# A decoder layer on one core: the weights' units made one by one, the heads' products split in two and turned in alternate banks, and a new order of every engine ahead of the walk

## The chip, the core and the metric

The kernel runs on one core of a Trainium2 chip. The time is device microseconds of the whole execution, the median of several runs; a profiled execution is one more run, whose trace is read below. A core has five engines with a list of instructions each: TensorE (PE), VectorE (DVE), ScalarE (ACT), GpSimd (POOL) and SyncE (SP), which here issues the DMAs. Each works through its list in order, and they wait for each other by semaphores alone. The page shows the loading of weights into PE as PEld.

## The reference

Input is x (4 batches of 512 tokens, width 512). Three residual parts follow each other, each on a layer norm of its input; only the first is touched by the change:

```
q  = rmsnorm(x @ w_qa, q_norm_w) @ w_qb          # 512 -> 384 -> 16 heads x (128 + 64)
kv = x @ w_kva                                   # 128 latents + 64 rotary columns
k_nope, v = rmsnorm(kv_c, kv_norm_w) @ w_kvb     # 128 -> 16 heads x (128 + 128)
q_rope, k_rope turned by cos and sin
out = softmax(causal(q k^T / sqrt(192))) v       # per head
x = x + out @ w_o                                # 16 x 128 -> 512
x = x + quantised_gated_mlp(layernorm(x))        # int8-like linear layers
x = x + mixture_of_experts(layernorm(x))         # 8 experts, the best 2 of each token
```

## The kernel before

Products in full precision are made of 16-bit pieces: a number becomes a high and a low fp16 part, and three of the four partial products are summed in PSUM (TRI). For that each weight is first divided by its largest magnitude, its unit. The largest value of each partition comes from DVE (`largest`), the maximum over partitions from POOL (`partition_all_reduce`, lines 1152 and 1157), its inverse and what hangs on it from DVE (`units_of_latents`, `units_of_heads`).

The attention absorbs weights. For each of 16 heads, ahead of everything else, w_qb and the key half of w_kvb are multiplied to one matrix (the query product) and the value half and w_o to another (the output product). A head is made so: PE turns five 128x128 blocks into PSUM (`transpose_head`, lines 1834 and 1836, banks 0 and 1); ACT writes the high parts (`split_head`, 1194 and 1196), DVE the low parts (1449 and 1453); for w_o ACT writes the high part (`split_out`, 1204) and POOL the low one (1146 and 1148); PE multiplies (`multiply_head`, 1846 into bank 2 and 1853 into bank 3); ACT and DVE take high and low parts of the two products out of PSUM (`head_products`, 1211 and 1214, 1463 and 1466). There are two buffers for a head's parts, and one pair of banks for turning.

Beside it stand the 16 tiles of 128 tokens, each with statistics and row norm (`prep_ln`, `prep_xn`, with a power of -0.5 on POOL, `prep_rstd`, line 1093), high and low part, a turn, the first projection (`prep_mm`, line 1871), the norm of the latents (`prep_norm`, line 1097, on POOL) and another turn. Tiles 0 to 3 are made ahead; they are turned by PE and copied out of PSUM by DVE and ACT (`prep_te`, `prep_out`). Later tiles are turned by DMA.

Then comes the walk over 32 pairs of heads and batches (`walk`, `pair`), whose first scores on PE are line 1937, and then the two other parts of the layer. The walk's order is written out by hand in `pair` on each engine. Ahead of it the order on each engine is that in which the code calls the helpers: for DVE from line 1716 on, for PE from `prep_t(0, Q_BANK)` on, and a loop over heads with conditions on h that sprinkle the tiles' steps among them. SP loads the weights in one DMA each, in the order w_qa, w_kva, x, the two norms, w_kvb, the rotary tables, w_qb, w_o.

Of the kernel before, what the change touches and what calls it, by code (L numbers as in the profile page):

```python
# [17 lines left out]
B, L, D = 4, 512, 512  # L18
P = 128
# [16 lines left out]
def decoder_layer(nc, x, fside, ctxw, w_qa, q_norm_w, w_qb, w_kva, kv_norm_w, w_kvb, w_o,  # L36
# [16 lines left out]
    with es:  # L53
# [5 lines left out]
        scal = es.enter_context(nc.sbuf_tensor("scal", [P, 40], fp32))  # L59
# [14 lines left out]
        amaxq = scal[:, 31:34]  # L74
# [65 lines left out]

        SO = arena[:, early_free:early_free + H * D]
# [7 lines left out]
        HO = take(2 * 2 * D, fp16)  # L149
        HBT = take(2 * 2 * QC * P, fp16)  # L150
        HKT = take(2 * 2 * 2 * P, fp16)
# [5 lines left out]
        wa_in, wb_in, wk_in, wo_in, nw_in = (sem(n) for n in ("wa_in", "wb_in", "wk_in", "wo_in", "nw_in"))  # L157
# [118 lines left out]

        def rows_turned(eng, n):

            if n < TB:
                eng.wait_ge(xn_te, n + 1)  # L280
            else:
                eng.wait_ge(xn_in, 16 * (n - TB + 1))

        def latents_turned(eng, n):

            if n < TB:
                eng.wait_ge(ct_te, n + 1)
            else:
                eng.wait_ge(ct_in, 16 * (n - TB + 1))

        def keys_turned(eng, n):

            if n < TB:
                eng.wait_ge(kr_te, n + 1)
            else:
                eng.wait_ge(kr_in, 16 * (n - TB + 1))
# [690 lines left out]
        def _(sp):  # L987
            def load_xa(b):
# [10 lines left out]
            sp.dma_start(qnw, q_norm_w.rearrange("(c p) -> p c", p=P), allow_slow_non_contiguous=True).then_inc(nw_in, 16)  # L999
            sp.dma_start(knw, kv_norm_w.rearrange("(c p) -> p c", p=P), allow_slow_non_contiguous=True).then_inc(nw_in, 16)  # L1000
            sp.dma_start(SK, w_kvb).then_inc(wk_in, 16)
# [3 lines left out]
            sp.dma_start(SB.rearrange("p (c n) -> p c n", c=QC),  # L1005
                         w_qb.rearrange("(c p) n -> p c n", p=P)).then_inc(wb_in, 16)
            sp.dma_start(SO.rearrange("p (h n) -> p h n", h=H),
                         w_o.rearrange("(h p) n -> p h n", p=P)).then_inc(wo_in, 16)
# [43 lines left out]
            load_xt(TB)  # L1052
            turn_rows(TB)
# [21 lines left out]
        def _(pool):  # L1075
# [23 lines left out]
            def rope_sin(i):  # L1099

                pool.wait_ge(r_swap, i + 1)
                pool.tensor_tensor(RSW, RSW, SINT, ALU.mult).then_inc(r_sin, 1)  # L1102
# [39 lines left out]
            def split_out(h, hp):  # L1142

                pool.wait_ge(ho_hi, h + 1)
                o, w = hp * 1024, HOF[:, hp * D:(hp + 1) * D]
# [3 lines left out]

            prep_rstd(0)  # L1150
            pool.wait_ge(amax_done, 1)
            pool.partition_all_reduce(amx[:, 0:3], amax[:, 0:3], P, RMAX).then_inc(amax_all, 1)
            prep_rstd(1)
            prep_norm(0)
            prep_norm(1)
            pool.wait_ge(amax_done, 2)
            pool.partition_all_reduce(amx[:, 3:5], amax[:, 3:5], P, RMAX).then_inc(amax_all, 1)
            pool.wait_ge(units, 2)
            for h in range(H):
                split_out(h, h & 1)  # L1160
                if h == 1:
                    prep_rstd(2)
                if h == 2:
                    prep_rstd(3)
                if h == 5:
                    prep_norm(2)
                if h == 9:
                    prep_norm(3)
                    prep_rstd(TB)
            pool.wait_ge(tab_made, 2)  # L1170
            rope_sin(0)
            rope_sum(0)
            rope_split(0, 0)
# [5 lines left out]
        def _(act):  # L1179
            act.preload_act_table_set("exp_and_others")  # L1180
            def split_rope(k):

                src = SB.rearrange("p (c h n) -> p c h n", c=QC, h=H)[:, :, 8 * k:8 * k + 8, DN:DN + DR]
# [5 lines left out]
            def split_head(h, hp):  # L1189

                if h >= 2:
                    act.wait_ge(hw_o, h - 1)
                act.wait_ge(hw_t, h + 1)
                act.activation(HBT[:, hp * 768:hp * 768 + 384], banks[0][:, 0:384], ACT.Copy, scale=ainv[:, 3:4])
                for kv in range(2):
                    last = act.activation(HKT[:, hp * 512 + kv * 256:hp * 512 + kv * 256 + P],
                                          banks[1][:, kv * P:(kv + 1) * P], ACT.Copy, scale=ainv[:, 1 + kv:2 + kv])
                last.then_inc(hw_hi, 1)

            def split_out(h, hp):  # L1200

                if not (h < 2):
                    act.wait_ge(hw_o, h - 1)
                act.activation(HO[:, hp * 1024:hp * 1024 + D], at(SO, h * D, D), ACT.Copy,
                               scale=ainv[:, 4:5]).then_inc(ho_hi, 1)

            def head_products(h, hp):
# [4 lines left out]
                               ACT.Copy).then_inc(hw_qh, 1)  # L1212
                act.wait_ge(hw_o, h + 1)
                act.activation(wo(0, h), banks[3][:, :], ACT.Copy).then_inc(hw_oh, 1)

            def prep_hi(n):
                act.wait_ge(xn_made, n + 1)
                if 0 < n <= TB:
                    act.wait_ge(xn_t, n)
                elif n > TB:  # L1220
                    act.wait_ge(xn_in, 16 * (n - TB))
# [115 lines left out]
            def norm_weights(c):  # L1337

                act.wait_ge(wb_in, 16)
                act.wait_ge(nw_in, 32)  # L1340
                w = SB[:, c * 3072:(c + 1) * 3072]
                act.activation(w, w, ACT.Copy, scale=qnw[:, c:c + 1]).then_inc(normed, 1)

            prep_hi(0)
            act.wait_ge(units, 1)
            act.activation(WA[:, 0:DC * AW], SA, ACT.Copy, scale=ainv[:, 0:1]).then_inc(wa_hi, 1)
            prep_te(0, Q_BANK)
            prep_hi(1)
            norm_weights(0)
            act.wait_ge(tab_t, 1)  # L1350
            act.activation(COST, banks[0][:, :], ACT.Copy).then_inc(tab_made, 1)
            act.activation(SINT, banks[1][:, :], ACT.Copy).then_inc(tab_made, 1)
            prep_squares(0)
            prep_te(1, Q_BANK)
            norm_weights(1)
            prep_scale(0)
            prep_cn(0, 0, 0)
            norm_weights(2)
            prep_squares(1)
            prep_scale(1)  # L1360
            prep_cn(1, 0, 1)
            act.wait_ge(units, 2)
            split_head(0, 0)
            split_out(0, 0)
            split_head(1, 1)
            split_out(1, 1)
            prep_hi(2)
            for h in range(H):
                hp = h & 1
                head_products(h, hp)  # L1370
                if h + 2 < H:
                    split_head(h + 2, hp)
                    split_out(h + 2, hp)
                n = 2 if h < 6 else 3
                if h in (0, 7):
                    split_rope(h // 7)
                if h in (1, 5):
                    prep_te(2 + h // 5, Q_BANK)
                if h in (2, 6):
                    prep_squares(n)  # L1380
                if h == 3:
                    prep_hi(3)
# [735 lines left out]
```

## Time and profile before

| | us |
|---|---|
| three runs: median (lowest to highest) | 1153.63 (1151.76 to 1155.04) |
| the profiled execution | 1153.1 |
| its span, first to last instruction | 1151.3 |
| PE busy in the span | 960.8 (83%) |
| DVE busy | 960.7 (83%) |
| ACT busy | 646.9 (56%) |
| POOL busy | 248.7 (22%) |

The span is what the instructions cover; the execution's own time is 1.8 us longer. Busy shares are means over stages that differ: of the 40 slices of the page, 28.8 us each, PE fills 90% or more of the tenth to the twenty-ninth, and less than 80% of each of the first seven. The stages are best read apart. All times in the rows below are from the start of the span; line numbers are those of the kernel before.

### The profile page before, as it was taken

What the parts mean: (1) busy time and instruction counts of PE and PEld (TensorE: products, weight loads), DVE (VectorE), ACT (ScalarE), POOL (GpSimd) and SP (SyncE); (2) the same over time, 40 slices, a digit from 0 to 9 for tenths busy, and PEclk for the clock granted to TensorE, in tenths of its full rate; (3) what the DMA queues carried; (4) which work ended last, traced back from release to release, by engine and by line L of the source; (5) the groups of instructions that cost most, each with busy time, mean ns of one, the idle gap of its engine ahead of it and who ended that gap; (6) DMA issues with size and microseconds to landing.
All of it is one profiled execution on the core that took longest, in us unless ns stands there. A gap on an engine that the chain in (4) does not pass through costs nothing.

```text
span 1151.3 us, 17911 instructions
## 1 busy us (share of the span) xinstructions
PE 960.8 (83%) x5622; PEld 548.8 (48%) x5640; DVE 960.7 (83%) x2901; ACT 646.9 (56%) x1437; POOL 248.7 (22%) x268
## 2 busy tenths in 40 slices
PE   0447567889999999999999999999978566659997
PEld 0234334455555555555555555555535355434554
DVE  4767749999989988989989999988968888857886
ACT  1446656766557556656656657565514674754342
POOL 1035632212112112112112212121100123221221
PEclk9758779999999999999999999999989887768999
DMA  9300004444434436444446334335364430002333
GB/s 350 147 1 1 10 3 89 85 84 80 94 71 82 89 72 158 83 79 84 84 79 156 72 69 70 70 83 122 69 211 127 130 110 1 1 0 37 79 88 92
DMA packets 247662, 98.20 MB, mean 85 GB/s; under 512 B 221832, under 2 KB 233096, under 8 KB 247056
## 3 DMA queue, kind: packets, MB, share of 16 engines
q1 hardware_dynamic: 247568, 97.06, 36.9%
q8 instruction: 46, 0.75, 0.3%
q14 instruction: 48, 0.39, 0.1%
HBM read 36.06 MB, written 7.34 MB: 38 GB/s over the span
## 4 chain that ended last, share of the span: by engine, by line
DVE 45%; PE 40%; ACT 5%; issue 5%; DMA 3%; POOL 1%; SPq 0%; DVEq 0%; ACTq 0%; POOLq 0%
PE bank L1968 8%; DVE bank L1556 5%; DVE arena L1573 5%; DVE arena L1581 5%; PE bank L955 5%; PE bank L1919 4%; PE bank L1871 4%; PE bank L1953 4%; PE bank L1898 3%; DVE arena L731 2%; DVE arena L733 2%; DVE arena L1588 2%; PE bank L964 2%; DVE arena L697 2%; DVE arena L1565 2%
## 5 line engine op out<-in xcount | busy, mean ns | idle before, releaser
L1257 ACT ACTIVATE arena<-bank,arena 128x128 f32<-128x128 f32 (+3 forms) x256 | 134.4, 525 | 98.8 <-DVE arena L1556 97.6
L1968 PE MATMUL bank<-arena 128*128 128x512 f16 x768 | 178.0, 379 | 1.9 <-DVE arena L1607 1.9
L1581 DVE SCALAR_TENSOR_TENSOR arena<-arena 128x128 f16<-128x128 f32 (+3 forms) x256 | 141.1, 551 | 9.1
L1556 DVE CUSTOM_DVE_ANT_0 bank<-bank,maskw,scal 128x128 f32<-128x128 f32 (+3 forms) x256 | 141.2, 552 | 5.4 <-PE bank L1941 5.2
L1953 PE MATMUL bank<-arena 128*128 128x512 f16 (+3 forms) x768 | 119.3, 307 | 21.1 <-DVE arena L1588 12.2
L1919 PE MATMUL bank<-arena 128*128 128x512 f16 x576 | 136.4, 382 | 0.0
L1573 DVE TENSOR_SCALAR arena<-arena 128x128 f16<-128x128 f32 (+3 forms) x256 | 122.9, 480 | 7.3 <-DVE arena L1565 0.3
L1968 PEld LDWEIGHTS bank<-arena 128*128 128x128 f16 x768 | 73.3, 98 | 81.3 <-issue 3.1
L1953 PEld LDWEIGHTS bank<-arena 128*128 128x128 f16 x768 | 72.5, 100 | 80.4 <-issue 34.1
L1102 POOL TENSOR_TENSOR arena<-arena 128x512 f32<-128x512 f32 x32 | 45.3, 1415 | 291.1 <-ACT arena L1276 278.5
L1276 ACT ACTIVATE arena<-bank 32x512 f32<-32x512 f32 x128 | 75.2, 587 | 24.5 <-PE bank L1898 23.2
L1937 PE MATMUL bank<-arena 128*128 128x128 f16 (+3 forms) x256 | 76.9, 301 | 10.9 <-DVE arena L1593 5.3
L1267 ACT ACTIVATE arena<-bank 128x512 f16<-128x512 f32 x64 | 38.2, 597 | 80.8 <-PE bank L1919 80.4
L1919 PEld LDWEIGHTS bank<-arena 128*128 128x128 f16 x576 | 56.8, 99 | 55.7 <-issue 2.0
L1288 ACT ACTIVATE arena<-arena 64x512 f16<-64x512 f32 x128 | 79.9, 624 | 1.1
L1938 PE MATMUL bank<-arena 128*128 128x128 f16 (+3 forms) x256 | 76.9, 300 | 0.0
L1939 PE MATMUL bank<-arena 128*128 128x128 f16 (+3 forms) x256 | 76.9, 300 | 0.0
L1940 PE MATMUL bank<-arena 128*128 128x128 f16 (+3 forms) x256 | 76.8, 300 | 0.0
L1941 PE MATMUL bank<-arena 128*128 128x128 f16 (+3 forms) x256 | 76.8, 300 | 0.0
L1871 PE MATMUL bank<-arena 128*128 128x384 f16 (+1 forms) x384 | 55.5, 305 | 21.2 <-DVE arena L1423 15.9
L857 PE MATMUL bank<-identf,arena 128*128 128x128 f32 x192 | 37.7, 357 | 36.2 <-DVE arena L743 32.3
L1898 PE MATMUL bank<-arena 128*128 128x512 f16 x288 | 67.4, 379 | 0.0
(199 smaller groups left out, 1891.9 us busy)
## 6 DMA issues: line engine op xcount, KB each, us to landing
arena<-arena SPq DMA_TRANSPOSE x308, 2.8
arena<-in_L_attn_w_qb SPq DMA_DIRECT2D x1, 4608.0 KB, 21.5
arena<-in_x SPq DMA_DIRECT2D x4, 1024.0 KB, 6.0
arena<-in_L_attn_w_o SPq DMA_DIRECT2D x1, 4096.0 KB, 31.5
arena<-in_fside_BxS2xS SPq DMA_DIRECT2D x4, 1024.0 KB, 8.1
arena<-in_L_ffn_w SPq DMA_DIRECT2D x8, 512.0 KB, 8.0
out<-arena SPq DMA_DIRECT2D x16, 256.0 KB, 2.4
arena<-in_x SPq DMA_DIRECT2D x12, 256.0 KB, 3.2
```

The source lines that it names most:

```text
L1257: act.activation(pf(k), banks[S_BANKS[G % 3]][:, 0:n], ACT.Exp, bias=NB[:, k:k + 1], scale=-1.0, accum_out=SUM[:, k:k + 1]).then_inc(s_exp, 1)
L1288: last = act.activation(QR[a:a + DR, o:o + L], RT1[h * DR:(h + 1) * DR, :], ACT.Copy)
L1556: dve.tensor_tensor_reduce(out=sc, in0=sc, in1=maskw[:, L - n:L], scale=nsc_exp, scalar=3.0e38, op0=ALU.add, op1=ALU.min, accum_out=NB[:, ...
L1573: dve.tensor_scalar(ph(k).rearrange("p (t l w c) -> p w t l c", l=2, w=2, c=P // 2)[:, :, :, 0, :], pf(k).rearrange("p (t w c) -> p w t c" ...
L1581: dve.scalar_tensor_tensor(out=ph_part(k, 1), in0=pf(k).rearrange("p (t c) -> p t c", c=P), scalar=R4[:, k:k + 1], in1=ph_part(k, 0), op0= ...
L1871: last = pe.matmul(banks[bank][:, 0:wid], XNT[:, (a * DC + c) * P:(a * DC + c + 1) * P], WA[:, w:w + wid], start=(k == 0), stop=(k == 3 * ...
L1898: last = pe.matmul(banks[R_BANK][:, :], wr(b, c, i & 7), ct(bp, a, c, 0, L), start=(k == 0), stop=(k == 3 * QC - 1))
L1919: last = pe.matmul(banks[Q_BANK][:, :], wq(a, c, (i & 7) * 2 + h), ct(bp, b, c, 0, L), start=(k == 0), stop=(k == 3 * QC - 1))
L1937: pe.matmul(bank[:, 0:n], qn(h, 0, q, P), ct(bp, 0, QC, 0, n), start=True, stop=False)
L1938: pe.matmul(bank[:, 0:n], qn(h, 0, q, P), ct(bp, 1, QC, 0, n), start=False, stop=False)
L1953: last = pe.matmul(banks[O_BANK][:, kt * P:L], cn(bp, a, kt), pt(h, b, kt, kt * P, L - kt * P), start=(kt == 0 and n == 0), stop=(kt == TB ...
L1968: last = pe.matmul(banks[Y_BANK][:, :], ot(gp, a, k, (q & 3) * P, P), wo(b, gp * GH + k), start=(k == 0 and n == 0), stop=(k == GH - 1 and ...
```

## The change

Nothing that is computed changes. What changes is how it is cut and ordered ahead of the walk:

- **Units one by one.** One reduction over partitions for each of four groups: the latent weights, the two halves of w_kvb, w_qb, w_o. Each has its own maxima, its own reduction and its own unit instructions.
- **Pieces.** w_qb comes in three DMAs and w_o in two, with a semaphore each; the scaling of w_qb by its norm goes in six halves, its maxima too, those of w_o in four parts. The scaling of w_kvb by its norm moves from DVE to ACT.
- **Heads.** The products of a head are two calls of their own (`multiply_q` and `multiply_o` on PE, `product_q` and `product_o` on ACT and DVE). Heads 3, 5, 7, 9 and 11 are turned in banks 5 and 6, the others in banks 0 and 1. There are three buffers for the parts of query and key weights and four for those of w_o.
- **Tiles.** Only tiles 0 and 1 are turned by PE ahead of the walk; tiles 2 and 3 by DMA, issued on SP ahead of the walk's transposes (TURNED = 2 in the waits).
- **Order.** The loops over heads give way to lists of calls, written out for each engine.

The core of the diff, without most of the lists:

```diff
+        HO_RING, HW_RING = 4, 3
+        TURNED = 2
+        def turn_banks(h):
+            return (5, 6) if h in (3, 5, 7, 9, 11) else (0, 1)
...
+            for c in range(QC):
+                sp.dma_start(SB[:, c * H * (DN + DR):(c + 1) * H * (DN + DR)], w_qb[c * P:(c + 1) * P, :]).then_inc(wb_in[c], 16)
...
             load_xt(TB)
+            turn_rows(2)
+            turn_rows(3)
+            turn_latents(2)
+            turn_latents(3)
             turn_rows(TB)
...
+            def largest_of_all(k, first, n):
+                pool.wait_ge(amax_done, k + 1)
+                pool.partition_all_reduce(amx[:, first:first + n], amax[:, first:first + n], P, RMAX).then_inc(amax_all, 1)
...
+            largest_of_all(0, 0, 1)
             prep_rstd(0)
-            pool.wait_ge(amax_done, 1)
-            pool.partition_all_reduce(amx[:, 0:3], amax[:, 0:3], P, RMAX).then_inc(amax_all, 1)
             prep_rstd(1)
+            prep_rstd(2)
+            largest_of_all(1, 1, 2)
             prep_norm(0)
+            largest_of_all(2, 3, 1)
             prep_norm(1)
-            pool.wait_ge(amax_done, 2)
-            pool.partition_all_reduce(amx[:, 3:5], amax[:, 3:5], P, RMAX).then_inc(amax_all, 1)
-            pool.wait_ge(units, 2)
-            for h in range(H):
-                split_out(h, h & 1)
...
+            largest_of_all(3, 4, 1)
+            split_out(0)
+            prep_rstd(3)
+            prep_norm(2)
+            split_out(1)
...
+            def norm_keys():
+                act.wait_ge(kn_in, 48)
+                act.activation(SK, SK, ACT.Copy, scale=knw).then_inc(normed, 1)
...
-                own(dve.tensor_scalar(amx[:, 0:3], amx[:, 0:3], 1e-30, None, ALU.max))
-                own(dve.reciprocal(ainv[:, 0:3], amx[:, 0:3]))
-                own(dve.tensor_tensor(uk, amx[:, 0:1], amx[:, 1:2], ALU.max))
-                own(dve.reciprocal(ainv[:, 1:2], uk))
-                own(dve.tensor_scalar(sc_kr, ainv[:, 1:2], amx[:, 0:1], None, ALU.mult))
+                own(dve.tensor_scalar(amx[:, 0:1], amx[:, 0:1], 1e-30, None, ALU.max))
+                own(dve.reciprocal(ainv[:, 0:1], amx[:, 0:1]))
...
+            def units_of_output():
+                dve.wait_ge(amax_all, 4)
...
+            def multiply_o(h):
+                pe.wait_ge(hw_lo, h + 1)
                 pe.wait_ge(ho_lo, h + 1)
                 if h > 0:
                     pe.wait_ge(hw_ol, h)
...
             prep_t(0, Q_BANK)
-            pe.wait_ge(wa_lo, 1)
-            prep_mm(0)
             rope_tables()
             pe.wait_ge(xn_te, 1)
             prep_t(1, Q_BANK)
+            pe.wait_ge(wa_lo, 1)
+            prep_mm(0)
+            pe.wait_ge(cf_made, 1)
+            prep_mm(1)
+            transpose_head(0)
...
+            multiply_o(10)
+            multiply_q(10)
+            pe.wait_ge(wr_lo, 1)
+            pe.wait_ge(hw_lo, 12)
+            rope_mm(0)
+            multiply_q(11)
+            multiply_o(11)
```

How it moves instructions. On POOL, from the first tiles' powers to the first low part of w_o. [...] Before:

```order
L1093 TENSOR_TENSOR arena<-arena,scal 128x1
L1152 ISA
L1152 ISA scal<-scal 128x3
L1093 ISA
L1093 TENSOR_TENSOR arena<-arena,scal 128x1
L1097 TENSOR_TENSOR arena<-arena,scal 128x2 x2
L1157 ISA
L1157 ISA scal<-scal 128x2
L1146 ISA
L1146 TENSOR_SCALAR arena<-arena,scal 128x512
```

In the changed kernel, from the reduction for the key weights on (that for the latent weights and the powers of tiles 0 to 2 stand ahead of it):

```order
L1112 ISA
L1112 ISA scal<-scal 128x2
L1120 ISA
L1120 TENSOR_TENSOR arena<-arena,scal 128x2
L1112 ISA
L1112 ISA scal<-scal 128x1
L1120 ISA
L1120 TENSOR_TENSOR arena<-arena,scal 128x2
L1112 ISA
L1112 ISA scal<-scal 128x1
L1171 ISA
L1171 TENSOR_SCALAR arena<-arena,scal 128x512
```

What moved: two reductions became four, each between powers of different tiles, and the last one now stands directly ahead of the splits.

On PE, two heads in the middle of the stretch. L1834, L1836 (L2035, L2037) are the turns, L1846 (L2048) the query product, L1853 (L2060) the output product. Before:

```order
L1834 MATMUL bank0<-identf,arena 128x128 x3
L1836 MATMUL bank1<-identf,arena 128x128 x2
L1846 MATMUL bank2<-arena 128x128 x9
L1853 MATMUL bank3<-arena 128x512 x3
L1834 MATMUL bank0<-identf,arena 128x128 x3
L1836 MATMUL bank1<-identf,arena 128x128 x2
L1846 MATMUL bank2<-arena 128x128 x9
L1853 MATMUL bank3<-arena 128x512 x3
```

In the changed kernel, from head 3's turn on:

```order
L2035 MATMUL bank5<-identf,arena 128x128 x3
L2037 MATMUL bank6<-identf,arena 128x128 x2
L2060 MATMUL bank3<-arena 128x512 x3
L2048 MATMUL bank2<-arena 128x128 x9
L2035 MATMUL bank0<-identf,arena 128x128 x3
L2037 MATMUL bank1<-identf,arena 128x128 x2
L2035 MATMUL bank5<-identf,arena 128x128 x3
L2037 MATMUL bank6<-identf,arena 128x128 x2
L2060 MATMUL bank3<-arena 128x512 x3
L2048 MATMUL bank2<-arena 128x128 x9
```

What moved: turns of two heads stand next to each other in different pairs of banks, and the output product of a head comes apart from its query product.

## Rows read from the trace of the kernel before

**Rows 1.** PE in order of time, 90 to 164 us (start us, us, engine, line, operation).

```profile
93.70 0.81 PE L1853 MATMUL bank<-arena 128*128 128x512 f16 x3
...
105.87 1.49 PE L1853 MATMUL bank<-arena 128*128 128x512 f16 x3
...
163.31 0.27 PE L1937 MATMUL bank<-arena 128*128 128x128 f16 x1 [5.05 <-DVE arena L1466]
```

**Rows 2.** Chain that ended last, 0 to 165 us (start us, us, what).

```profile
3.68 12.84 DMA arena<-in_L_attn_w_kvb
...
25.60 2.22 ACT arena L1346
27.93 2.63 DVE arena L1423
30.61 5.28 PE bank L1871 x24
...
54.22 8.59 DVE scal L1716
```

**Rows 3.** Busy us of PE, PEld, DVE, ACT, POOL; granted clock; DMA share; GB/s.

```profile
68.54:163.31 94.77, 58.71 (x372) 37.75 (x373) 61.01 (x140) 58.34 (x131) 51.09 (x40) 0.73 0.02 4
120.00:140.00 20.00, 9.49 (x63) 6.34 (x62) 16.10 (x35) 11.56 (x28) 12.01 (x10) 0.76 0.01 1
```

**Rows 4.** POOL in order of time; in brackets the idle time before.

```profile
2.41 0.29 POOL L1085 TENSOR_SCALAR_AFFINE_SELECT ident<-ident 128x128 f16<-128x128 f16 x1 [0.50 <-POOL arena L1082]
...
3.15 0.29 POOL L1088 TENSOR_SCALAR_AFFINE_SELECT maskw<-maskw 128x128 bf16<-128x128 bf16 x1
11.05 0.57 POOL L1093 TENSOR_TENSOR arena<-arena,scal 128x1 f32<-128x1 f32 x1 [7.60 <-DVE arena L1481]
23.63 0.39 POOL L1152 PARTITION_ALL_REDUCE scal<-scal  x1 [12.01 <-DVE scal L1728]
31.65 0.60 POOL L1093 TENSOR_TENSOR arena<-arena,scal 128x1 f32<-128x1 f32 x1 [7.64 <-DVE arena L1481]
...
62.95 0.38 POOL L1157 PARTITION_ALL_REDUCE scal<-scal  x1 [8.29 <-DVE scal L1716]
70.45 1.58 POOL L1146 TENSOR_SCALAR arena<-arena,scal 128x512 f32<-128x512 f32 x1 [7.13 <-ACT arena L1204]
...
117.99 1.56 POOL L1146 TENSOR_SCALAR arena<-arena,scal 128x512 f32<-128x512 f32 x1 [0.39 <-ACT arena L1204]
...
120.75 0.72 POOL L1097 TENSOR_TENSOR arena<-arena,scal 128x2 f32<-128x2 f32 x1
```

**Rows 5.** DVE in order of time.

```profile
6.74 2.55 DVE L1716 TENSOR_REDUCE scal<-arena 128x1 f32<-128x2304 f32 x1 [6.74 <-DMA arena<-in_L_attn_w_kva]
...
92.41 0.54 DVE L1463 TENSOR_TENSOR arena<-bank,arena 128x384 f16<-128x384 f32 x1
92.88 0.67 DVE L1466 TENSOR_TENSOR arena<-bank,arena 128x512 f16<-128x512 f32 x1
93.48 0.60 DVE L1449 SCALAR_TENSOR_TENSOR arena<-bank,scal,arena 128x384 f16<-128x384 f32 x1
...
94.52 0.54 DVE L1463 TENSOR_TENSOR arena<-bank,arena 128x384 f16<-128x384 f32 x1
...
126.01 0.20 DVE L1523 CAST arena<-arena 128x64 f16<-128x64 f32 x1
126.12 1.15 DVE L1524 CAST arena<-arena 128x64 f16<-128x64 f32 x1
```

**Rows 6.** Groups by line on ACT, 0 to 165 us.

```profile
L1214 ACT ACTIVATE arena<-bank 128x512 f16<-128x512 f32 x16 | 9.7, 604 | 1.0 <-PE bank L1853 1.0
...
L1342 ACT ACTIVATE arena<-arena,scal 128x3072 f32<-128x3072 f32 x3 | 8.6, 2854 | 0.0
```

**Rows 7.** SP in order of time.

```profile
9.32 4.52 SPq L1007 DMA_DIRECT2D arena<-in_L_attn_w_o  x1
```

**Rows 8.** DMA issues, 0 to 60 us (KB each, us to landing).

```profile
arena<-in_L_attn_w_o SPq DMA_DIRECT2D x1, 4096.0 KB, 31.5
```

More of the change, by code:

```diff
@@ L1347, in _ @@
+            prep_hi(1)
+            norm_keys()
             prep_te(0, Q_BANK)
[L1348 to L1352, printed above, removed]
+            norm_weights(0, 0)
+            norm_weights(0, 1)
+            norm_weights(1, 0)
             prep_squares(0)
+            norm_weights(1, 1)
+            norm_weights(2, 0)
@@ new lines, in _ @@
+            product_o(5)
+            product_q(5)
+            split_head(8)
+            product_o(6)
+            split_out(9)
+            product_q(6)
+            split_out(10)
+            product_o(7)
+            prep_cn(2, 0, 2)
+            split_head(9)
+            product_q(7)
+            prep_scale(3)
+            product_o(8)
+            product_q(8)
+            split_head(10)
+            split_out(11)
+            product_o(9)
+            product_q(9)
+            split_head(11)
@@ new lines, in _ @@
+            split_out(12)
+            split_head(12)
+            product_o(10)
+            product_q(10)
+            split_out(13)
+            rope_swap(0)
+            product_q(11)
+            product_o(11)
+            split_head(13)
+            prep_hi(4)
+            product_q(12)
+            product_o(12)
+            split_out(14)
+            split_head(14)
+            split_out(15)
+            product_o(13)
+            product_q(13)
+            prep_cn(3, 0, 3)
+            split_head(15)
@@ new lines, in _ @@
+            prep_rope(2, 2)
+            split_head(2)
+            product_q(1)
+            prep_lo(3)
+            split_head(3)
+            product_o(1)
+            prep_srq(2)
+            product_q(2)
+            split_head(4)
+            product_o(2)
+            product_q(3)
+            prep_rope_sum(2)
+            split_rope(0)
+            product_o(3)
+            prep_ln(4)
+            split_head(5)
+            split_head(6)
+            product_o(4)
+            product_q(4)
@@ new lines, in _ @@
+            prep_var(3)
+            prep_rope(3, 3)
+            prep_split(2)
+            product_o(5)
+            product_q(5)
+            split_head(7)
+            product_o(6)
+            split_head(8)
+            product_q(6)
+            prep_srq(3)
+            product_o(7)
+            prep_rope_sum(3)
+            product_q(7)
+            split_head(9)
+            product_o(8)
+            prep_split(3)
+            product_q(8)
+            split_head(10)
+            product_o(9)
@@ new lines, in _ @@
+            product_q(9)
+            split_head(11)
+            product_q(10)
+            product_o(10)
+            split_head(12)
+            rotate(0)
+            prep_xn(4)
+            product_q(11)
+            product_o(11)
+            split_head(13)
+            product_q(12)
+            product_o(12)
+            split_head(14)
+            product_o(13)
+            product_q(13)
+            split_rope(1)
+            product_q(14)
+            split_head(15)
+            product_o(14)
```

490 lines of the change are left out of this document (286 added, 204 removed).

## The prediction

> **What bounds the kernel now.** I read the span in equal slices first, then the chain that ended last up to 165 us, then each engine's instructions in order of time there. The first scores of the walk start at 163.31 us [rows 1], and nothing behind them is edited. So the question is when the walk can start.
>
> The chain shows two parts. Up to 68.5 us it is the units of the weights: 12.84 us for w_kvb to land, then the first projection (L1871) waits until 30.61, behind the key weights although it needs only the latent weights' unit (2.22 us on ACT, 2.63 on DVE); and the 8.59 us maximum over w_o, before which no head starts [rows 2]. From 68.5 to 163.3 it is the sixteen heads: 94.8 us, of which DVE is busy 61.0, PE 58.7, ACT 58.3, POOL 51.1 [rows 3]. No engine is full; each waits for the next through one pair of banks. That leaves DVE 33.8 us of idle time, the most that a better order can return without making DVE's work less.
>
> **The price to find: reloads on POOL.** [...] Before there are four around the two reductions, after there are eight around four, and they alternate with the small powers (rstd, norm) that DVE waits for. [...] Its price R is bounded by the idle times that contain one: 0.50 us ahead of the first affine_select, 7.64 ahead of L1093 and 7.13 ahead of L1146 [rows 4]; both of these ended with their input, so they are upper bounds. The exchange in question is that of the last two rows, and all gaps around a reduction are long enough to hide one; I take R = 7.1 and keep 0.5 for the range. [...]
>
> **The ladder to the first output split.** POOL is free at 3.44 [rows 4]. With R = 7.1:
> - reduction of the latent weights 10.5 to 10.9 (DVE's maximum 6.74 + 2.55 = 9.3 is earlier [rows 5]). Reload to 18.0; rstd of tile 0 ends at 18.6, where before it started at 11.05 [rows 4]. DVE stands behind it: 7 us lost at once.
> - DVE then does three tiles' statistics and the latent weights' low half (2.63) to 26.4; ACT scales the keys 22.6 to 26.3 (3072 columns took 2.85, so 4096 take 3.8 [rows 6]); two key maxima end at 30.9. The first projection starts at 28.4: of the 13 us that its own unit should bring, 2 remain.
> - reduction of the keys 31.0 to 31.4; reload to 38.5, hidden, as DVE gives tile 0's variance at 39.3.
> - The maximum over the queries in six parts, with a quarter of w_o's among them (issued at 9.32, landed 31.5 later [rows 7, 8]; its first half must be there at 39), ends at 46.3. Reload to 47.2, reduction to 47.6, query units at 48.3. From here heads' query parts can start, 20 us sooner than before; head 0 is split on DVE at 51.7.
> - reload to 54.7, norm of tile 1 to 55.5; DVE waits 2.7 for it. The last half of w_o's maximum (8.59 / 2 = 4.3) ends at 60.3; reload to 62.6, reduction to 63.0, output unit at 63.7.
> - reload to 70.1. The first output split on POOL starts at 70.1 where before it started at 70.45 [rows 4]: the reloads eat the whole lead on this path.
>
> The split takes 117.99 to 120.75 = 2.8 [rows 4], so 72.8; the product on PE 1.3 (between 0.81 and 1.49 [rows 1]), ACT 0.6 [rows 6]: DVE gets its first output product at 74.8. Its idle time ahead of that costs nothing more; six pieces for tiles 1 to 3 fill it.
>
> The other edits lie inside this ladder: four more unit instructions and six more maxima on DVE cost their fixed 0.2 each, some 2 us, and the key weights' scaling that moves to ACT gives 2.4 back; the DMA pieces of w_qb and w_o are issued in the place of the whole ones. Head products wait for nothing new but the rings.
>
> **The heads.** In the stretch of 94.8 us DVE ran 140 instructions in 61.0 [rows 3]. Ahead of 74.8 now stand the splits of heads 0 and 1 (6), query product 0 (1), statistics and row norm of tiles 2 and 3 and tile 2's variance (12), tile 2's low half (1). The four copies out of PSUM of tiles 2 and 3 go, since the DMA turns them, and tile 4's low half moves behind. That is 25, and 115 / 140 x 61.0 = 50.1 us remain. One head is 0.47 + 0.60 + 1.04 of it [rows 5].
>
> Waits: I stepped through the four lists as the order gives them, with 2.8 per split on POOL, 1.1 and 0.6 on ACT, and PE in the middle of its two levels. DVE then waits 10.8 in all: 2.1 at heads 4 and 2 (transposes, POOL), 0.8 behind tile 3's projection, 3.5 where rope_mm and its swap on ACT stand ahead of product 11, 1.1 at head 14 (heads 12 to 15 use one pair of banks), 1.5 at the last two products, 1.8 in ten pieces. As a check, 50.1 of 60.9 is a busy share of 0.82; DVE reached 16.10 / 20 = 0.81 in the densest stretch before [rows 3].
>
> POOL: sixteen splits of 2.8 from 70.1, with 5 us of other work, end at 120 if never held up, so POOL is not last. The DMA of tiles 2 and 3 (turn_rows, turn_latents) stands on SP ahead of every probability's transpose; its last, tile 3's latents at 107 + 3, comes before rope_mm at 112. Tile 4's low half now ends just behind the heads, and SP's turn_rows(4) waits for it; the projection of tile 4 comes some 5 us into the walk and its transpose takes 3, so I cost it at nothing, up to 1 us if PE is quicker there.
>
> **Sum.** 74.8 + 50.1 + 10.8 = 135.7 for the walk's start, 27.6 ahead of 163.3. The profiled execution took 1153.1 (span 1151.3 and 1.8 around it), 0.5 under the median of 1153.63: 1153.1 - 27.6 = 1125.5.
>
> **Rivals.**
> 1. Reloads are cheap, or hidden better. With R = 0.5 the ladder is DVE's work alone: output unit 54.8, first output product 61.5 instead of 74.8, hence 1112. For it: 0.50 [rows 4]. [...]
> 2. PE stays at its lower clock level in the heads. [...] Its 58.7 us there are 58.7 x 0.73 / 0.5 = 86 at the lower level. Some three quarters of that work still stands behind 72.8 (sixteen output products, fifteen of query, thirteen heads' transposes, one of two projections, nothing of the tiles' transposes): 64 us. With the waits of 10.8 it ends at 148: 1138. Against it: PE will idle less than before, when it had the upper level about half the time.
> 3. The chain per head stays. The products still leave through one bank each (2 and 3), so if DVE keeps its 33.8 / 16 = 2.1 of idle per head, the end is 74.8 + 50.1 + 33.8 = 158.7: 1148. Against it: transposes no longer wait for both products, three slots hold weights and four outputs.
> 4. Slower: the exchanges take longer than any gap of before could show, since they now follow each other and four of them fall into the loading of the weights. The idle time ahead of the first reduction, 12.01 [rows 4], leaves room for that on the way to the reduction's code. With R = 12 both ways the ladder becomes: reduction 15.4, rstd 28.4, keys 45.4, norm 58.1, queries 70.5, norm 83.2, w_o 95.6, first split 108. That is 38 later, so the walk starts at 174: 1163. Each us of R costs about 38 / 4.9 = 7.8 there, and from R = 10.6 on nothing is left of the gain. Against it: the way back is bounded by 7.13 and 7.64, the latter during the loading, and the second way there by 8.29 [rows 4].
>
> **Chances and range.** Forecast 0.66, rival 1 0.15, rival 2 0.09, rival 3 0.05, rival 4 0.03, anything else 0.02. Under 0.3% (3.5 us) this kernel's runs, 1151.8 to 1155.0, can't be told apart. Faster: the forecast and rivals 1 to 3, less the end of 3: 0.94; same 0.03; slower 0.03. The range goes from the cheap reload with some waits gone (1106) to the lower clock with 2 us more (1140).
>
> **What would show it.** In POOL's list, bare idle times near 7 us around each of four reductions with the input long there, rstd(0) near 18 instead of 11; the first projection near 28; w_kvb gone from the chain; the first output split near 70; DVE idle some 10 us between 75 and 135; first scores near 135. It is wrong if the reductions follow their maxima within 1 us (rival 1), if the granted clock in the heads is near 0.5 (rival 2), if DVE waits 2 us in each head again (rival 3), or if the bare gaps on POOL are 11 us and more (rival 4). Not in the sum: DVE instructions that POOL's work lengthens beyond what the 61.0 holds already. A cast of 64 columns took 1.15 once and 0.20 at its neighbour [rows 5]; POOL, busy 54% of the heads before, will be busy some 80%. Three or four more such cases are in the range's upper end.

## The result, and the profile after

The changed kernel takes 1126.32 us (median of four runs, 1123.77 to 1128.42), against 1154.34 for the kernel before (1151.76 to 1155.19): a ratio of 0.976, with a 95% interval of 0.973 to 0.979. The profiled execution took 1124.7 us, its span 1122.9; forecast were 1125.5, with a range of 1106 to 1140. The first scores of the walk start at 135.01 us, where before they started at 163.31 [rows 1]. Behind them nothing moved: 1153.1 - 163.31 = 989.8 before, 1124.7 - 135.01 = 989.7 after; the traces of the experiments put this part between 988.1 and 992.7, so single traces agree on it to 2 or 3 us. So the whole change of time stands ahead of the walk, and that is where to look.

POOL in order of time (start us, us, engine, line, operation; in brackets the idle time before and what ended it), against [rows 4]; L1112 is the reduction over partitions, L1116 `prep_rstd`, L1120 `prep_norm`, L1171 the first step of `split_out`:

```profile
13.17 0.38 POOL L1112 PARTITION_ALL_REDUCE scal<-scal  x1 [9.72 <-issue]
20.99 0.59 POOL L1116 TENSOR_TENSOR arena<-arena,scal 128x1 f32<-128x1 f32 x1 [7.44 <-issue]
...
25.85 2.89 POOL L1116 TENSOR_TENSOR arena<-arena,scal 128x1 f32<-128x1 f32 x1 [1.67 <-DVE arena L1609]
35.63 0.37 POOL L1112 PARTITION_ALL_REDUCE scal<-scal  x1 [6.89 <-issue]
43.14 0.73 POOL L1120 TENSOR_TENSOR arena<-arena,scal 128x2 f32<-128x2 f32 x1 [7.14 <-DVE arena L1626]
49.76 0.38 POOL L1112 PARTITION_ALL_REDUCE scal<-scal  x1 [5.88 <-DVE scal L1871]
57.32 0.73 POOL L1120 TENSOR_TENSOR arena<-arena,scal 128x2 f32<-128x2 f32 x1 [7.18 <-issue]
64.01 0.38 POOL L1112 PARTITION_ALL_REDUCE scal<-scal  x1 [5.96 <-issue]
71.26 1.57 POOL L1171 TENSOR_SCALAR arena<-arena,scal 128x512 f32<-128x512 f32 x1 [6.88 <-issue]
...
85.77 1.16 POOL L1173 TENSOR_TENSOR arena<-arena 128x512 f16<-128x512 f32 x1
```

The word to look for is `issue`: ahead of the instruction the engine waited for nothing that the profile shows. What the prediction calls a reload or an exchange is a bare `ISA` row in the order of POOL, one ahead of each reduction and one ahead of the next ordinary instruction. None has a record here, and what POOL does there no trace shows; below, an exchange stands for such a row, and what can be measured is the idle time that holds it. Six of the eight gaps around the four reductions read so; the two that name DVE give only upper bounds. Three of the way back to ordinary instructions are 7.44, 7.18 and 6.88 us, the ways to a reduction 5.96, 6.89 and, for the first of the program, 9.72.

The chain that ended last, up to the first output product, now holds the ends of six of these gaps (the four longest are shown), and w_kvb's landing [rows 2] is gone from it (start us, us, what):

```profile
9.21 3.97 issue
13.62 7.37 issue
...
54.49 2.83 issue
...
68.72 2.54 issue
71.26 1.58 POOL arena L1171
72.92 1.16 POOL arena L1173
74.21 1.45 PE bank L2060 x3
```

PE's three landmarks, in order of time: the first projection (before 30.61), the first output product, the first scores.

```profile
30.96 4.49 PE L2078 MATMUL bank<-arena 128*128 128x384 f16 x24
...
74.21 1.44 PE L2060 MATMUL bank<-arena 128*128 128x512 f16 x3 [8.76 <-POOL arena L1173]
...
135.01 0.27 PE L2144 MATMUL bank<-arena 128*128 128x128 f16 x1 [2.27 <-DVE arena L1594]
```

The first projection and the first split on POOL come no earlier than before (30.96 against 30.61, 71.26 against 70.45). All of the 28 us is won between that split and the walk. The stretch from DVE's first output product to the first scores (us, busy us of PE, PEld, DVE, ACT, POOL, granted clock, DMA share, GB/s), against [rows 3]:

```profile
76.32:135.01 58.69, 40.82 (x292) 25.80 (x291) 52.04 (x116) 46.11 (x107) 46.28 (x35) 0.88 0.09 18
```

DVE is idle 6.65 us there. In the kernel before, the same copy of the first output product and the stretch from it to the first scores are:

```profile
79.52 0.69 DVE L1466 TENSOR_TENSOR arena<-bank,arena 128x512 f16<-128x512 f32 x1
```

```profile
79.52:163.31 83.79, 53.87 (x350) 34.58 (x351) 55.92 (x127) 53.40 (x120) 45.09 (x35) 0.74 0.02 4
```

DVE was idle 27.9 us in it. So of the 28.3 us by which the walk starts earlier, 21.2 are idle time of DVE that is gone, 3.9 are DVE's work that is no longer there, and 3.2 come from the earlier first output product (76.32 against 79.52). DVE's longer waits that remain, in order of time:

```profile
113.78 0.56 DVE L1588 TENSOR_TENSOR arena<-bank,arena 128x384 f16<-128x384 f32 x1 [1.33 <-ACT arena L1255]
...
117.19 0.69 DVE L1733 TENSOR_TENSOR arena<-bank,arena 128x512 f32<-128x512 f32 x1 [1.21 <-ACT arena L1323]
...
122.76 0.69 DVE L1594 TENSOR_TENSOR arena<-bank,arena 128x512 f16<-128x512 f32 x1 [0.83 <-ACT arena L1261]
124.36 0.62 DVE L1574 SCALAR_TENSOR_TENSOR arena<-bank,scal,arena 128x384 f16<-128x384 f32 x1 [0.91 <-ACT arena L1237]
...
132.48 0.56 DVE L1588 TENSOR_TENSOR arena<-bank,arena 128x384 f16<-128x384 f32 x1 [0.70 <-ACT arena L1255]
```

Some 5.8 of the 6.65 us lie behind 110 us, around the rope weights' product and the last heads.

### The profile page after: what moved, and what is told of

Its sections match the earlier page's. It is cut to its first block, busy times and chain, and to the rows that moved or that the text cites. A ratio compares the mean times of both kernels' runs of the same rounds, so it can differ in the third digit from the quotient of the medians.

```text
span 1122.9 us, 17889 instructions
## 1 busy us (share of the span) xinstructions
PE 951.0 (85%) x5602; PEld 543.4 (48%) x5602; DVE 956.5 (85%) x2907; ACT 648.4 (58%) x1439; POOL 252.9 (23%) x270
## 4 chain that ended last, share of the span: by engine, by line
DVE 51%; PE 33%; issue 7%; ACT 3%; DMA 3%; POOL 2%; SPq 0%; DVEq 0%; ACTq 0%; POOLq 0%
PE bank L2175 8%; DVE bank L1688 5%; DVE arena L1705 5%; PE bank L2126 4%; DVE arena L1713 4%; PE bank L2160 4%; PE bank L2078 3%; PE bank L2105 3%; DVE arena L826 3%; DVE arena L744 2%; DVE arena L746 2%; DVE arena L1720 2%; DVE arena L710 2%; DVE scal L1848 2%; DVE arena L756 2%
## 5 line engine op out<-in xcount | busy, mean ns | idle before, releaser
L2175 PE MATMUL bank<-arena 128*128 128x512 f16 x768 | 177.8, 379 | 1.9 <-DVE arena L1739 1.9
L2126 PE MATMUL bank<-arena 128*128 128x512 f16 x576 | 136.3, 382 | 0.0
L1323 ACT ACTIVATE arena<-bank 32x512 f32<-32x512 f32 x128 | 75.3, 588 | 25.0 <-PE bank L2105 23.7
L2078 PE MATMUL bank<-arena 128*128 128x384 f16 (+1 forms) x384 | 56.2, 308 | 18.1 <-ACT arena L1289 12.8
L569 ACT ACTIVATE arena<-arena 128x512 f32<-128x512 f32 (+1 forms) x64 | 34.1, 603 | 59.0 <-DVE arena L748 58.8
## 6 DMA issues: line engine op xcount, KB each, us to landing
arena<-in_L_attn_w_qb SPq DMA_DIRECT2D x3, 1536.0 KB, 16.4
```

What stands on the lines that cost most here:

```text
L2078: last = pe.matmul(banks[bank][:, 0:wid], XNT[:, (a * DC + c) * P:(a * DC + c + 1) * P], WA[:, w:w + wid], start=(k == 0), stop=(k == 3 * ...
L2126: last = pe.matmul(banks[Q_BANK][:, :], wq(a, c, (i & 7) * 2 + h), ct(bp, b, c, 0, L), start=(k == 0), stop=(k == 3 * QC - 1))
L2175: last = pe.matmul(banks[Y_BANK][:, :], ot(gp, a, k, (q & 3) * P, P), wo(b, gp * GH + k), start=(k == 0 and n == 0), stop=(k == GH - 1 and ...
```

## The experiments

Theory: the exchanges on POOL set the ladder up to the first output split, and from there DVE's work and its few waits set the walk's start; the gain is idle time of DVE in the heads. Rivals: the exchanges are off the path; the units' separation brings the gain; the alternate pairs of banks alone bring it. Ratios are to the kernel before, run beside each. Differences to the changed kernel are between medians taken at different times, over which the median of the kernel before moved between 1152.89 and 1156.26, so 2 or 3 us of such a difference say little.

**No exchange, after.** Each reduction is replaced by an addition of the same size, so that the maximum over the partitions is left out:

```
-  pool.partition_all_reduce(amx[...], amax[...], P, RMAX)
+  pool.tensor_tensor(amx[...], amax[...], amax[...], ALU.add)
```

> [...] Theory (the exchanges set the ladder to the first output split): the bare gaps of 6 to 7 us on POOL go, rstd(0) ends near 11 instead of 21, the first output split starts at 55 to 60 instead of 71, and about that much less time: 1112 us (1108 to 1117). Rival (the ladder is not what decides; the sixteen heads are, and what the ladder gives up comes back as waits in them): the first split is earlier, but the walk starts within 3 us of 135.0, and the time stays at 1124 to 1127.

Measured: 1111.67 us (ratio 0.962, 0.960 to 0.965), 14.6 less than the changed kernel. POOL in order of time:

```profile
9.21 0.19 POOL L1112 TENSOR_TENSOR scal<-scal 128x1 f32<-128x1 f32 x1 [6.04 <-DVE scal L1848]
10.99 0.56 POOL L1116 TENSOR_TENSOR arena<-arena,scal 128x1 f32<-128x1 f32 x1 [1.59 <-DVE arena L1609]
...
54.85 1.57 POOL L1171 TENSOR_SCALAR arena<-arena,scal 128x512 f32<-128x512 f32 x1 [2.14 <-ACT arena L1249]
```

Up to the first split no gap ends with `issue` any more. The first split is 16.4 us earlier, the walk's first scores stand at 119.87, 15.1 earlier. The theory holds: of eight gaps with an exchange, some 57 us of POOL, 15 us were on the path.

**No exchange, before.** The same edit in the kernel before.

> The kernel before with its two reductions replaced in the same way (the maximum over the partitions is left out). Theory: before, three of the four exchanges lie beside DVE's maxima, and the last, 7.1 us ahead of the first split at 70.45, is on the path; so the first split starts 6 to 7 us earlier and the time falls by about that: 1147 (1145 to 1150). Rival (that one is covered too, for instance by the wait for ACT's scaling of w_o): within 2 us of 1154.

Measured: 1153.6 us (ratio 0.9989, 0.9973 to 1.0004). The theory missed here, and the reason matters. POOL around the second reduction's place:

```profile
62.20 0.24 POOL L1157 TENSOR_TENSOR scal<-scal 128x2 f32<-128x2 f32 x1 [8.22 <-DVE scal L1716]
69.75 1.58 POOL L1146 TENSOR_SCALAR arena<-arena,scal 128x512 f32<-128x512 f32 x1 [7.31 <-ACT arena L1204]
```

With no exchange in it, the gap that was 7.13 in [rows 4] is 7.31 and still ends with ACT. In the kernel before all four exchanges were covered by DVE's and ACT's work, as far as 1153.6 against 1154.45 can tell, and those gaps did not measure an exchange: they could only bound it from above.

**One more exchange.** Two instructions without readers, ahead of the first split:

```
   largest_of_all(3, 4, 1)
+  pool.tensor_tensor(scal[:, 31:32], half[:, 0:1], half[:, 1:2], ALU.add)
+  pool.partition_all_reduce(scal[:, 32:33], amax[:, 0:1], P, RMAX)
   split_out(0)
```

> The changed kernel with one small addition and a fifth reduction over partitions, both without a reader, between the reduction over w_o and the first output split, so that two more exchanges stand on POOL there. Theory: each takes about 7 us on the path, the first split starts at 84 to 86 instead of 71.3, and the time is 1139 us (1135 to 1141). [...] Rival (POOL's list is not on the path, DVE's pieces fill the wait): at most 3 us more.

Measured: 1141.53 us (ratio 0.989, 0.987 to 0.992), 15.2 more than the changed kernel and half a us above the range that the theory gave. POOL:

```profile
65.78 0.38 POOL L1112 PARTITION_ALL_REDUCE scal<-scal  x1 [5.97 <-issue]
72.83 0.18 POOL L1184 TENSOR_TENSOR scal<-scal 128x1 f32<-128x1 f32 x1 [6.67 <-issue]
78.92 0.38 POOL L1185 PARTITION_ALL_REDUCE scal<-scal  x1 [5.91 <-issue]
86.08 1.57 POOL L1171 TENSOR_SCALAR arena<-arena,scal 128x512 f32<-128x512 f32 x1 [6.78 <-issue]
```

Two exchanges more, 12.6 us (6.67 and 5.91), each about as long as the others behind the first that end with `issue` (5.97 to 7.49), though the added reduction starts only 12.8 us after the end of the one ahead of it. Split, walk and time all move by 15, of which the added instructions and exchanges make 13; the other 1.8 were there already at the reduction over w_o (65.78 against 64.01), behind a first exchange of 11.21 us instead of 9.72. POOL's list is the path up to the first split, and no wait behind it absorbs anything.

**One pair of banks.**

```
-  return (5, 6) if h in (3, 5, 7, 9, 11) else (0, 1)
+  return (0, 1)
...
+  multiply_o(3)
   transpose_head(6)
-  multiply_o(3)
```

The second part lets head 6's turn wait behind head 3's output product on PE (the text below says head 7's, which is a slip).

> The changed kernel with all heads turned in the one pair of banks 0 and 1, as before; head 6's turn then stands behind head 7's output product. The halves of the products, the units and every other order stay. Theory: alternation lets DVE split a head while the next is turned; without it the idle 2 us per head of before returns in the ten heads that stand in pairs, some 5 to 10 us in all: 1131 to 1137 us. Rival (the splitting of the products and the deeper rings did that, and the transposes fit between the splits on one pair): at most 2 us more.

Measured: 1150.07 us (ratio 0.9962, 0.9952 to 0.9973), 23.7 more than the changed kernel, far outside what was expected. The stretch from DVE's first output product to the walk:

```profile
78.19:156.32 78.13, 46.90 (x292) 30.36 (x291) 49.50 (x116) 46.76 (x107) 46.37 (x35) 0.76 0.07 13
```

The same instructions, DVE's work even a little shorter, but 28.6 us of idle DVE, and PE's granted clock back to 0.76. This stretch is 19.4 us longer; it also starts 1.9 us later, and the rest of the difference stands behind the walk's start. Taken alone this would say that the pairs of banks are the change. The next runs test whether it is so, since the order was written for two pairs.

**The regular order, two pairs and one.** PE, ACT and DVE go back to the regular order behind the first heads; the places of the tiles' pieces stay near the same heads:

```
 PE:  T(h+1) Q(h) O(h)      (T turn, Q query product, O output product)
 DVE: q(h) o(h) split(h+2)  + pieces of the tiles
 ACT: q(h) o(h) split(h+2)  + pieces of the tiles
```

> The changed kernel with the heads behind the first in the regular order of the kernel before, on PE, ACT and DVE alike (turn of head h+1, query product h, output product h; DVE: both products of h, then the split of h+2), and the two pairs of banks kept. The ladder, the rings and the DMA's turning stay. Theory (two pairs of banks shorten the chain of a head in any order): 1124 to 1130 us. Rival (the irregular order by itself fills DVE's waits): some 0.5 to 1 us of wait in each head, 1132 to 1142.

> As the run with the regular order, but all heads turned in banks 0 and 1: the order that belongs to one pair, on one pair. Theory (the pairs of banks themselves cost what the one-pair run showed, 24 us, whatever the order): 1143 to 1152 us. Rival (that run lost its time because an order made for two pairs was forced on one; the right order on one pair loses little): 1128 to 1138, within 4 us of the regular order on two pairs.

Measured: 1135.78 us on two pairs (ratio 0.983, 0.979 to 0.987), 1137.66 on one (0.984, 0.982 to 0.987). The same stretch, first two pairs:

```profile
79.11:145.04 65.93, 42.99 (x292) 28.12 (x291) 50.93 (x116) 46.75 (x107) 46.61 (x35) 0.84 0.08 16
```

and one pair:

```profile
79.01:148.07 69.06, 43.18 (x292) 26.14 (x291) 52.85 (x116) 46.40 (x107) 46.31 (x35) 0.87 0.08 15
```

Both runs missed their theory and fell into their rival's range. In the regular order the pairs are worth 2 us, less than the runs scatter (1132.36 to 1141.44 on two pairs). So the 24 us of the run before were the price of forcing one pair on an order made for two: there a head's turn stands on PE ahead of the products of earlier heads, and with one pair it must wait until the head before it has left the banks. DVE's idle time ahead of its copies of the output products, 2.4 us in the changed kernel, was 13.6 in that run. The theory as it stood (the banks themselves) has fallen. On two pairs the written order is 9.5 us better than the regular one, 7.2 of it in this stretch: neither part does it alone.

**The turn of head 12 ahead.** In the regular order DVE waited 6.40 us for head 12 behind the rope weights' product. One line of PE's list moves:

```
+ transpose_head(12)
  rope_mm(0)
- transpose_head(12)
```

> The regular order on two pairs of banks with one turn moved: head 12's stands on PE ahead of the rope weights' product instead of behind it. In the run before, that product waited 1.44 us for a DMA, took 4.0 us, and DVE waited 6.40 us for head 12's turn behind it. Theory: these 6.4 us and no more are lost to that place; with 1 to 2 us coming back in other waits, 1130 to 1132 us. Rival (the wait is for the chain of the rope weights and moves on to the next head): 1134 to 1137.

> The same moved turn with all heads in banks 0 and 1. If the pairs of banks are worth no more than the order lets them be: 1132 to 1135 us, at most 4 us above the same order on two pairs. If one pair makes a chain of its own once the other wait is gone: 1136 to 1139.

Measured: 1133.57 and 1134.61 us (ratios 0.984, 0.982 to 0.986, and 0.985, 0.983 to 0.987). By the ratios neither differs from the run without the move, and the first met neither its theory nor its rival. The trace on two pairs shows where the 6.40 us went. That wait is 0.86 now and DVE's idle time in the stretch falls from 15.0 to 10.8, but the wait for the rope weights' swap on ACT (DVE's L1733) grows from 1.96 to 3.65, and the same 116 instructions of DVE take 53.33 us instead of 50.93. The stretch is 1.8 us shorter. Two pairs and one are again within 2 us.

**Two slots.** A slot is a buffer for the split query and key weights of one head (`HW_RING`); the kernel before had two, the changed kernel has three. First in the written order, then in the regular one on one pair:

```
-  HO_RING, HW_RING = 4, 3
+  HO_RING, HW_RING = 4, 2
```

> The changed kernel with two slots for the heads' split weights instead of three (as before); all orders stay. Theory (ACT's split of a head then waits until the product two heads back has read its slot, which stands ahead of it on PE in most places): 1126 to 1130 us. Rival (the third slot is what lets the turns run ahead): 1134 or more.

> The regular order on one pair of banks with head 12's turn ahead, and two slots for the heads' split weights instead of three. In the changed kernel's own order two slots cost 7 us. Theory (slots and pairs of banks are worth what the order uses of them; in the regular order ACT splits head h+2 only behind both products of h, so a third slot is never in use): 1133 to 1137 us, as with three slots. Rival (a third slot is worth its 7 us in any order): 1140 to 1143.

Measured: 1133.55 us (ratio 0.984, 0.982 to 0.985) in the written order, 7.2 more than with three; 1133.56 (0.981, 0.978 to 0.984) in the regular order, no more than the 1134.61 with three. The stretch in the written order with two slots, 3.7 us longer, its idle DVE 11.2 us instead of 6.65:

```profile
77.57:139.96 62.39, 39.31 (x292) 24.54 (x291) 51.22 (x116) 45.93 (x107) 46.72 (x35) 0.91 0.08 17
```

The first of these missed its forecast of 1126 to 1130, the second met it: slots, like banks, are worth what the order uses of them. The stretch in the regular order, on one pair and with two slots:

```profile
78.40:145.85 67.45, 42.46 (x292) 26.62 (x291) 53.07 (x116) 46.72 (x107) 46.09 (x35) 0.85 0.08 15
```

**The units' separation alone**, in the kernel before, with three reductions (w_qb and w_o still share one). POOL's part of the edit; DVE makes the units and the low half of the latent weights accordingly:

```
-  prep_rstd(0)
-  pool.wait_ge(amax_done, 1)
-  pool.partition_all_reduce(amx[:, 0:3], ...)
+  pool.wait_ge(amax_done, 1)
+  pool.partition_all_reduce(amx[:, 0:1], ...)
+  prep_rstd(0)
   prep_rstd(1)
+  pool.wait_ge(amax_done, 2)
+  pool.partition_all_reduce(amx[:, 1:3], ...)
```

> The kernel before with the units' separation alone: three reductions (latent weights; the two halves of the keys; queries and w_o), the low half of the latent weights made as soon as their own unit is there, the first head's turn still behind the queries' maximum. Theory: the new exchange stands ahead of tile 0's rstd, which ends near 21 instead of 11.6, DVE's list shifts by some 5 to 9 us and what the first projection gains is lost again: 1157 to 1163 us. If the 1.5 us that the kernel without exchanges is faster at most shows that the ladder of before has slack: 1154 to 1156. Rival (the separation alone brings the first projection forward, and the heads with it): 1144 to 1150.

Measured: 1164.68 us, slower than before (ratio 1.0079, 1.0062 to 1.0095) and 1.7 above the range that the theory gave. POOL:

```profile
14.45 0.38 POOL L1151 PARTITION_ALL_REDUCE scal<-scal  x1 [11.00 <-issue]
22.56 0.59 POOL L1093 TENSOR_TENSOR arena<-arena,scal 128x1 f32<-128x1 f32 x1 [7.73 <-issue]
```

rstd of tile 0 starts at 22.56 instead of 11.05. The first projection comes at 29.30 instead of 30.61, but the first split on POOL at 80.75 instead of 70.45, and the first scores at 173.69, 10.4 later. Alone this part of the change loses 9 us; the exchanges that it adds eat more than the earlier projection brings.

**Maxima without the exchange.** A version for use: PE turns the column of maxima into a row, DVE takes its maximum, and a product with a row of ones hands it to all partitions:

```
+ pe.transpose(banks[3][0:1, c*P:(c+1)*P], amax[:, first+c:first+c+1], identf[...])
...
+ dve.tensor_reduce(mrow[:, 0:n], banks[3][0:1, 0:n*P]..., AX.X, ALU.max)
...
+ pe.matmul(banks[3][:, 256+4*k:256+4*k+n], ones1[...], mrow[:, 0:n], ...)
...
- largest_of_all(k, first, n)      # the four reductions on POOL
```

> The changed kernel with the maxima over partitions made without a reduction on POOL: PE turns the column of maxima into one row of a bank, DVE takes the row's maximum, and PE multiplies it by a column of ones, which gives it to all partitions; the units of keys, queries and output come one step later in DVE's order. Nothing is left out. Theory: the ladder is that of the run without exchanges, plus four small trips over PE (some 0.5 us of DVE and 1 to 2 us of waits each): 1112 to 1117 us. Rival (the trips wait on PE behind projections and turns, and cost what the exchanges did): 1122 to 1128.

Measured: 1113.52 us (1109.85 to 1113.87; ratio 0.964, 0.962 to 0.965): 12.8 us less than the changed kernel, better than both. The first trip on PE:

```profile
9.33 0.37 PE L2242 MATMUL bank<-identf,scal 128*1 128x128 f32 x1 [9.33 <-DVE scal L1848]
11.02 0.58 PE L2245 MATMUL bank<-scal,ones 1*128 1x1 f32 x2 [1.31 <-DVE scal L1884]
```

From the end of DVE's maximum to the unit's first instruction it takes 2.5 us (9.18 to 11.64) instead of 4.4 (9.19 to 13.58), and POOL's next instruction is not touched.

## Why the prediction was right, point by point

- **The price of an exchange.** 7.1 us was right in size and wrong in its reason. The two gaps it was read from, 7.64 and 7.13, are as long in a kernel without any exchange (7.63 and 7.31); that they ended with their input made them upper bounds, as the text said, but taking R = 7.1 from them was no reading of them. No run shows the ladder's R = 7.1 as one price of every exchange. In its place the gaps that end with `issue` show 6.88 to 7.44 on the way back, and on the way to a reduction 9.72 at first and 5.96 to 6.89 later on.
- **The ladder.** It is off at its first rungs and recovers. The first exchange took 9.72 instead of 7.1, so rstd of tile 0 starts at 20.99 (forecast 18.0) and the first projection at 30.96 (28.4). DVE's key maxima ended at 33.97 (30.9), and tile 2's rstd, 2.89 instead of 0.6, held up the exchange behind it, so the keys' reduction stood at 35.63 (31.0). The later exchanges to a reduction were 1 us cheaper than priced: the queries' reduction at 49.76 (47.2), w_o's at 64.01 (62.6), the first split at 71.26 (70.1), DVE's first output product at 76.32 (74.8). That the reloads eat the lead of the separated units was the right central point; the run with that part alone shows that it would have lost. But this trace's ladder is a short one. Eight traces (the changed kernel's and those with one pair, the regular order, the moved turn or two slots) have the same lists up to the first split, and in them it starts between 71.26, here, and 74.05. Against the middle of them the ladder of the prediction is 3 us short, not 1.2.
- **DVE's work in the heads.** 116 instructions for the 115 forecast, 52.04 us for 50.1. Scaling by the mean of before left out the lengthening beside POOL, which the text had named and not summed. That there is such a lengthening shows in the run with one pair of banks: the same 116 instructions took 49.50 us there, and they differ mostly where they read the arena, the kernel's buffer in SBUF, and not PSUM (L1565 6.6 us against 5.0, L1659 1.4 against 0.5, L1669 1.5 against 0.8). That POOL is the reason for all of it is argued, not shown.
- **The waits.** 6.65 us for 10.8. The late ones were found where forecast (around the rope weights' product, head 14, the last two products); the early ones at heads 4 and 2 and behind tile 3's projection, 2.9 us in the prediction, did not come but for 0.52 at head 6. PE's clock was granted at 0.88 there, between the two levels that this trace shows (1.00 from 79 to 91 us, 0.50 from 92 to 98) and nearer the upper one, where the forecast stepped with the middle of the two. That this is why is argued, not shown.
- **The sum.** 135.7 against 135.01: 1.5 late on the ladder, 1.9 more work and 4.1 less waiting. Three terms were mis-sized, and their errors cancel: the parts were the right ones, and that the sum hits within 1 us is luck, the more so as the trace has the shortest ladder of eight.
- **The rivals.** Cheap reloads were put at 1112; with none the kernel takes 1111.67, and DVE's first output product comes at 60.46 (61.5), so that ladder was right too. The lower clock did not come: 0.88 was granted in the heads, where that rival reckoned with 0.5. Its counter-argument, less idle time of PE, is not shown to set the clock: in the stretch PE was idle 29.9 of 83.8 us before, at 0.74, and 23.1 of 62.4 with two slots, at 0.91, about the same share. "The chain per head stays" was put at 1148, and one pair of banks under this order gives 1150.07. Slower exchanges did not come but for the first; that two more cost 15 us shows how near that danger lay.
- **Where the gain came from.** The prediction named DVE's idle time and gave the credit to all edits of the heads together. It also said that each engine waits for the next "through one pair of banks". The runs speak against that: on one pair, in the regular order, DVE's idle time in the stretch is 16.2 us, 11.8 with head 12's turn moved and 14.4 with two slots as well, where before it was 27.9. The runs divide the gain in part. In the regular order, on one pair and with two slots, 21 of 28 us are there (1133.56 against 1154.34), though the first split comes at 73.35, later than before. In its trace 13.5 of the 21.2 us of idle time are gone. What that run still has of the change is, among others, the work moved ahead of the split, the new places of the tiles' pieces, the tiles turned by DMA and the four output slots; which of them brings how much was not tried apart, so for the larger part of the gain it is shown where the time went, DVE's idle time, and not which edit returns it. The last 7 us or so need the written order, the second pair and the third slot together: without the slot 7.2 are lost, without the order 7 to 11, and without the pair 23.7, worse than with none of the three.

## What to carry to other kernels

Removing one part from a tuned order doesn't price that part: take the order back along with it before saying what banks or buffers are worth. A gap in a trace that ends with its input gives only an upper bound on what else may lie in it; a gap ended by `issue`, with the input long there, is better evidence, and a run without the suspect settles it. Reductions over partitions on POOL do not belong between small instructions that others wait for: here a third reduction cost 9 us where two had been covered, and moving all four to PE and DVE gave 12.8.

## What the runs showed of the hardware that was not expected

The gap with the first exchange is the longest, and it varies: 9.72 us here, 11.00 in the kernel with the units alone, 11.21 in the one with one more exchange, and 9.55 to 11.46 over ten kernels that have a reduction ahead of tile 0's rstd; the later gaps that end with `issue` are 5.85 to 8.58 in them. The first lies in the loading of the weights; whether that is the cause was not tried.

Some instructions of POOL and DVE were longer beside the other engine's, in both directions. POOL's 128x1 instruction at 25.85, in the list above, took 2.89 us where its like took 0.59, and one of DVE's 64 columns took 1.17, where its like took 0.22 at 105.10, beside POOL's of 1.16 at 85.77:

```profile
25.72 2.62 DVE L1531 SCALAR_TENSOR_TENSOR arena<-arena,scal 128x2304 f16<-128x2304 f32 x1
...
85.84 1.17 DVE L1659 TENSOR_TENSOR arena<-arena 128x64 f16<-128x64 f32 x1
```

Each short one ends just behind the long one that began before it: 28.74 behind 28.34, 87.01 behind 86.93. What holds the short one up the traces do not show. On the ladder the case at 25.85 let the exchange for the keys' reduction begin 2.3 us late; as their maximum ended only at 33.97, it delayed the reduction itself (35.63) by at most 1.7. In the run with the maxima on PE the same instruction takes 2.89 again.
